# New instruction orders for a six-layer transformer pipeline, and X loaded in three parts

**Profiler page.** One profiled execution on the slowest core, in us unless ns is written; L12 is line 12 of the kernel. 1 busy time (PEld: TensorE's weight loads), 2 busy tenths in 40 slices (PEclk: granted clock), 3 DMA queues, 4 the chain that ended last, 5 costly groups with the idle time before them and its releaser, 6 DMA issues.

```text
span 1636.2 us, 66314 instructions
## 1 busy us (share of the span) xinstructions
PE 1510.4 (92%) x26320; PEld 1300.5 (79%) x26320; DVE 1362.6 (83%) x2362; ACT 1393.7 (85%) x2646; POOL 1250.8 (76%) x1214
## 2 busy tenths in 40 slices
PE   5789999999999999999999999999999999999996
PEld 4678878888888878787878888887878888888885
DVE  5699888888888888888888888888888888889872
ACT  3578988899889889888988889898889888888986
POOL 5488878778887877787878778877878787777761
PEclk9899999999999999999999999999999999999997
DMA  5111111121121121121121121121112111111110
GB/s 144 46 41 48 45 31 46 33 83 45 34 64 38 45 73 45 32 68 35 45 77 40 33 64 48 36 66 48 46 33 69 43 37 40 36 45 34 48 46 22
DMA packets 91725, 79.83 MB, mean 49 GB/s; under 512 B 65690, under 2 KB 79006, under 8 KB 90654
## 3 DMA queue, kind: packets, MB, share of 16 engines
q1 hardware_dynamic: 90558, 75.34, 17.1%
q10 hardware_dynamic: 864, 0.26, 0.1%
HBM read 17.91 MB, written 1.05 MB: 12 GB/s over the span
## 4 chain that ended last, share of the span: by engine, by line
PE 64%; ACT 17%; issue 12%; DVE 5%; POOL 1%; DMA 0%; ACTq 0%; SPq 0%; DVEq 0%; POOLq 0%
PE bank L1064 53%; PE bank L1174 7%; ACT pz L680 4%; DVE parts L885 4%; PE bank L1209 3%; ACT sq L618 3%; ACT L607 2%; ACT L702 1%; ACT ot L687 1%; ACT gt L702 1%; ACT kt L642 1%; ACT es L672 1%; PE bank L1243 1%; ACT w_hi L591 0%; PE bank L1144 0%
## 5 line engine op out<-in xcount | busy, mean ns | idle before, releaser
L452 POOL TENSOR_TENSOR rot<-parts 128x512 f32<-128x512 f32 x384 | 491.9, 1287 | 133.4 <-DVE parts L885 131.0
L885 DVE TENSOR_TENSOR parts<-bank,rtab 128x1024 f32<-128x1024 f32 x384 | 459.2, 1207 | 118.2 <-ACT sq L618 118.1
L463 POOL TENSOR_TENSOR rot<-rot,rnorm 128x512 f32<-128x512 f32 x384 | 396.5, 1044 | 19.6 <-DVE rnorm L911 19.6
L469 POOL TENSOR_TENSOR es<-es,r 128x512 f32<-128x512 f32 x192 | 200.2, 1043 | 134.8 <-DVE r L937 134.8
L895 DVE TENSOR_REDUCE n<-sq 128x8 f32<-128x512 f32 x384 | 255.6, 678 | 33.9 <-ACT sq L618 32.7
L1064 PE MATMUL bank<-w_hi,x_hi 128*128 128x512 f32 x576 | 277.2, 481 | 2.9 <-DVE parts L885 1.8
L618 ACT ACTIVATE sq<-bank 128x512 f32<-128x512 f32 x384 | 229.1, 597 | 34.6 <-PE bank L1064 25.7
L1174 PE MATMUL bank<-ident,rot 128*128 128x128 f32 x1536 | 230.9, 273 | 4.6 <-POOL rot L463 3.9
L680 ACT ACTIVATE pz<-bank 64x512 f32<-64x512 f32 x384 | 226.3, 589 | 9.4 <-PE bank L1209 6.7
L1064 PE MATMUL bank<-w_lo,x_hi 128*128 128x512 f32 x576 | 229.9, 399 | 0.0
L1064 PE MATMUL bank<-w_hi,x_lo 128*128 128x512 f32 x576 | 229.3, 398 | 0.1
(11 more groups left out here) (87 smaller groups left out, 2817.1 us busy)
## 6 DMA issues: line engine op xcount, KB each, us to landing
vb<-v SPq DMA_DIRECT2D x96, 384.0 KB, 3.6
w_new<-in_Wqkv SPq DMA_DIRECT2D x6, 1536.0 KB, 8.2
vb<-v SPq DMA_DIRECT2D x48, 128.0 KB, 2.3
w_o<-in_Wo SPq DMA_DIRECT2D x6, 512.0 KB
xin<-x_tok SPq DMA_DIRECT2D x48, 64.0 KB, 2.5
xs<-x_tok SPq DMA_DIRECT2D x48, 64.0 KB, 2.1
xin<-x_tok SPq DMA_DIRECT2D x48, 56.0 KB, 2.9
xs<-x_tok SPq DMA_DIRECT2D x48, 56.0 KB, 2.1
```

The costliest lines, as they stand in the source:

```text
L452: g.tensor_tensor(rot[:, i * CH:(i + 1) * CH].rearrange(halves, z=2, c=HD), parts[:, b:b + CH].rearrange(halves, z=2, c=HD), parts[:, b + ...
L463: g.tensor_tensor(c, c, over(r, CHH, DH), ALU.mult).then_inc(s_sc[i], 1)
L469: g.tensor_tensor(e, e, over(r8[:, (u % 2) * PAIRS:(u % 2 + 1) * PAIRS], PAIRS, DH), ALU.mult)\
L885: d.tensor_tensor(parts[:, b:b + 2 * CH].rearrange("p (w h c) -> p w h c", w=2, c=DH), heads(bank[QK_BANK[i]][:, :]).unsqueeze(1).to_broad ...
```

**Timings so far.**

| | before |
|---|---|
| time, median of 3 runs (lowest to highest) | 1632.88 us (1631.48 to 1635.65) |
| the profiled execution: its time, its span | 1638.37 us, 1636.2 us |
| mean granted TensorE clock | 0.987 |
| TensorE matmul busy | 1510.4 us (92%) |
| TensorE weight load busy | 1300.5 us (79%) |
| ScalarE busy | 1393.7 us (85%) |
| VectorE busy | 1362.6 us (83%) |
| GpSimd busy | 1250.8 us (76%) |
| HBM read, written | 17.91 MB, 1.05 MB |
| chain that ended last | PE 64%, ACT 17%, issue 12%, DVE 5%, POOL 1% |

**Computes.**

```python
xn = _layernorm(x)
x = x + _L0_attn_ref(xn, ...) + _L0_ffn_ref(xn, ...)
# _L0_ffn_ref: 6 layers, 16 heads of 64, windows of 32 tokens
def attn_layer(x, Wqkv, qs, ksc, Wo):
    q, k, v = split(x @ Wqkv)                 # 128 -> 3 * 1024
    q, k = l2norm(q) * qs, l2norm(k) * ksc
    q, k = rotary(q, scale), rotary(k, 1 / scale)
    out = local_attention(q, k, v)            # own window and the one before
    return out @ Wo                           # 1024 -> 128
def ffn_layer(x, g, bln, W1, b1, W2, b2):
    hg = (layernorm(x) * g + bln) @ W1 + b1
    a, gate = split(hg)                       # 341 each
    return a * gelu(gate) @ W2 + b2
for i in range(6):
    x = attn_layer(shift_tokens(x), ...) + x
    x = ffn_layer(shift_tokens(x), ...) + x
```

**Change tried.** The kernel computes the same with the same arithmetic. Three things differ.

1. TensorE, ScalarE, VectorE and GpSimd run the pieces of one pipeline iteration in new orders, with new PSUM bank tables and the `freed` waits that go with them. The pieces themselves are the same code. The matmuls of a score group moved into a function of their own, which `scores` calls once for all heads.
2. X is loaded in three parts (sequence 0; 1 and 2; 3 to 7) where it was two (0; 1 to 7), and the layer-norm statistics and powers are done part by part.
3. The memsets of `vb`, `pz` and `ht` go from GpSimd to VectorE, and those left on GpSimd stand before its first power; ScalarE runs one small Exp before its first piece.

The tables, the load and the prologue (moved lines only):

```diff
-QK_BANK, T_BANK = (2, 5, 0, 2, 1, 3, 2, 3), (4, 1, 4, 1, 3, 4, 5, 0)
-V_BANK, P_BANK, O_BANK = (5, 2, 5, 2), (0, 0, 4, 1), (4, 0, 4, 0)
-S_BANK, W_BANK, H_BANK = ((6, 7), (6, 7)), (5, 5), (3, 3, 1)
-XIN_BANK, N_BANK, D_BANK = 4, 1, 2
-LAST_N2, LAST_SC = (3, 7), (3, 6)
+PARTS = ((0, 1), (1, 3), (3, SEQS))
+QK_BANK, T_BANK = (1, 3, 0, 5, 6, 5, 2, 3), (4, 5, 0, 6, 2, 3, 2, 7)
+V_BANK, P_BANK, O_BANK = (5, 4, 4, 1), (0, 4, 2, 7), (0, 7, 0, 4)
+S_BANK, W_BANK, H_BANK = ((6, 1), (7, 6)), (3, 3), (4, 1, 1)
+XIN_BANK, N_BANK, D_BANK = 1, 2, 1
+LAST_N2, LAST_SC = (3, 7), (3, 5)
...
-            sp.dma_start(tok[:, 1:], X4[:, 1:]).then_inc(s_x[1], 16)
+            for k, (a, b) in enumerate(PARTS):
+                if k:
+                    sp.dma_start(tok[:, a:b], X4[:, a:b]).then_inc(s_x[k], 16)
...
+            g.memset(kt[:, :], 0.0)
+            g.memset(xin[:, :], 0.0)
+            g.memset(xs[:, :], 0.0).then_inc(s_zero, 1)
...
-            first_powers(0, TILES, 2 * TILES)
-            g.memset(vb[:, :], 0.0)
-            first_powers(TILES, (SEQS - 1) * TILES, 2 * SEQS * TILES)
-            g.memset(xin[:, :], 0.0)
-            g.memset(xs[:, :], 0.0)
-            g.memset(ht[:, :], 1.0)
-            g.memset(pz[:, :], 0.0)
-            g.memset(kt[:, :], 0.0).then_inc(s_zero, 1)
+            for i in range(len(PARTS)):
+                first_powers(i)
...
+            a.activation(as2[:, :], ident[:, 0:TILES], ACT.Exp)
...
+            d.memset(vb[:, :], 0.0)
+
+            def first_moments(i):
+                a, b = TILES * PARTS[i][0], TILES * PARTS[i][1]
+                dve.wait_ge(s_x[i], 16)
+                for k in range(a, b):
+                    d.bn_stats(st0[:, k * 6:(k + 1) * 6], acc[:, k * P:(k + 1) * P]).then_inc(s_l0, 1)
+                dve.wait_ge(s_l0, a + b)
+                for k in range(a, b):
+                    d.bn_aggr(mv0[:, k * 2:(k + 1) * 2], st0[:, k * 6:(k + 1) * 6]).then_inc(s_l0, 1)
+
+            first_moments(0)
+            d.memset(pz[:, :], 0.0)
+            d.memset(ht[:, :], 1.0)
...
+            for i in range(1, len(PARTS)):
+                first_moments(i)
             dve.wait_ge(s_first, 16 * NFIRST)
-            dve.wait_ge(s_l0p, 2)
             for s in range(-1, SEQS + 1):
+                for i in range(1, len(PARTS)):
+                    if s + 2 == PARTS[i][0]:
+                        dve.wait_ge(s_l0p, i + 1)
                 first_attention(s)
```

The order on TensorE (each piece's guard `if live(...)` and its `freed` waits are cut from this diff):

```diff
             def iteration(n):
-        turn_p(n - 3, 3)
-        hidden(n - 5, 1)
-        project_out(n - 3, 0)
+        values(n - 3, 3)
         values(n - 3, 2)
-        project(n - 1, 4)
-        turn_qk(n - 2, 4)
+        turn_qk(n - 2, 5)
+        project_v(n - 2, 3)
         project_v(n - 2, 2)
-        turn_qk(n - 2, 7)
         project(n - 1, 5)
-        turn_qk(n - 2, 5)
-        project_v(n - 2, 3)
-        turn_qk(n - 2, 6)
-        take_in(n)
-        values(n - 3, 3)
         scores(n - 2, 1)
         hidden(n - 5, 2)
+        project(n - 1, 6)
         turn_p(n - 2, 0)
-        project(n - 1, 6)
         project_out(n - 3, 1)
+        take_in(n)
+        turn_qk(n - 1, 0)
         turn_qk(n - 1, 1)
         project(n - 1, 7)
-        turn_qk(n - 1, 0)
+        down(n - 5)
+        turn_qk(n - 1, 2)
+        turn_p(n - 2, 1)
+        project(n, 0)
-        down(n - 5)
         turn_normal(n - 4)
+        values(n - 2, 0)
+        values(n - 2, 1)
+        turn_qk(n - 1, 3)
+        project_v(n - 1, 1)
+        project(n, 1)
+        project(n, 2)
         project_v(n - 1, 0)
-        project(n, 0)
-        turn_qk(n - 1, 2)
-        turn_p(n - 2, 1)
-        turn_qk(n - 1, 3)
-        values(n - 2, 0)
-        values(n - 2, 1)
         scores(n - 1, 0)
         hidden(n - 4, 0)
-        project(n, 1)
-        project_v(n - 1, 1)
+        project(n, 3)
         turn_p(n - 2, 2)
-        project(n, 2)
-        project(n, 3)
+        turn_p(n - 2, 3)
+        project_out(n - 2, 0)
+        turn_qk(n - 1, 6)
+        project(n, 4)
+        hidden(n - 4, 1)
+        turn_qk(n - 1, 7)
+        turn_qk(n - 1, 4)
```

More of the change, by code:

```diff
@@ L375, in iteration @@
                 if live(n - 2):
+                    copy_v0(n - 2)
+                if live(n - 4):
+                    load_xs(n - 4)
+                if live(n - 2):
                     copy_v1(n - 2)
[L377 to L380, removed]
                 if live(n - 5):
@@ L492, in iteration @@
                 if live(n - 2):
-                    scale(n - 2, 7)
+                    scale(n - 2, 6)
+                    scale(n - 2, 4)
+                    scale(n - 2, 5)
                 if live(n - 1):
@@ L707, in iteration @@
             def iteration(n):
+                if live(n - 5):
+                    gelu(n - 5, 0)
                 if live(n - 1):
-                    square(n - 1, 2)
+                    square(n - 1, 3)
                 if live(n - 3):
+                    take_p(n - 3, 2)
                     take_p(n - 3, 3)
+                if live(n - 2):
+                    take_qk(n - 2, 6)
+                if live(n - 1):
+                    square(n - 1, 4)
+                    guard(n - 1, 0)
                 if live(n - 5):
@@ L719, in iteration @@
                 if live(n - 3):
-                    take_o(n - 3, 2)
+                    take_o(n - 3, 3)
+                if live(n - 2):
+                    exps(n - 2, 1)
                 if live(n - 1):
-                    square(n - 1, 4)
+                    first_root(n - 1, 0)
+                    half_square(n - 1, 0)
                 if live(n - 2):
+                    take_qk(n - 2, 7)
+                    take_qk(n - 2, 5)
                     take_qk(n - 2, 4)
+                    copy_v(n - 2, 3)
                 if live(n - 1):
-                    guard(n - 1, 0)
-                    logarithm(n - 1, 0)
+                    square(n - 1, 5)
                 if live(n - 2):
                     copy_v(n - 2, 2)
[L730 to L743, removed]
-                if live(n - 3):
[L745 to L749, removed]
+                if live(n - 3):
+                    take_o(n - 3, 2)
                 if live(n - 5):
@@ L752, in iteration @@
                     exp_and_log()
+                if live(n - 1):
+                    square(n - 1, 6)
                 if live(n - 2):
                     take_p(n - 2, 0)
+                if live(n):
+                    take_x(n)
                 if live(n - 1):
-                    square(n - 1, 6)
-                    take_qk(n - 1, 1)
+                    take_qk(n - 1, 0)
                 if live(n - 2):
@@ L772, in iteration @@
                 if live(n - 1):
-                    take_qk(n - 1, 3)
+                    take_qk(n - 1, 1)
                     guard(n - 1, 1)
-                    copy_v(n - 1, 0)
+                if live(n):
+                    square(n, 0)
+                if live(n - 1):
                     logarithm(n - 1, 1)
                     first_root(n - 1, 1)
+                if live(n - 2):
+                    exps(n - 2, 3)
+                if live(n - 1):
                     half_square(n - 1, 1)
                 if live(n - 2):
-                    exps(n - 2, 3)
                     take_o(n - 2, 0)
[L782 to L785, removed]
+                if live(n - 1):
+                    take_qk(n - 1, 3)
                 if live(n):
@@ L789, in iteration @@
                     copy_v(n - 1, 1)
+                if live(n - 4):
+                    affine(n - 4)
+                if live(n):
+                    next_hi(n)
+                if live(n - 1):
+                    copy_v(n - 1, 0)
                 if live(n - 2):
-                    take_p(n - 2, 2)
+                    take_o(n - 2, 1)
+                if live(n):
+                    square(n, 2)
             for n in range(STEPS + DEEP):
@@ L859, in _ @@
             first_normalise(0)
-            dve.wait_ge(s_l0, SEQS * TILES + TILES)
-            for k in range(TILES, SEQS * TILES):
-                d.bn_aggr(mv0[:, k * 2:(k + 1) * 2], st0[:, k * 6:(k + 1) * 6]).then_inc(s_l0, 1)
+            for i in range(1, len(PARTS)):
+                first_moments(i)
             dve.wait_ge(s_first, 16 * NFIRST)
-            dve.wait_ge(s_l0p, 2)
             for s in range(-1, SEQS + 1):
+                for i in range(1, len(PARTS)):
+                    if s + 2 == PARTS[i][0]:
+                        dve.wait_ge(s_l0p, i + 1)
                 first_attention(s)
-                if s == 1:
+                if s == 2:
                     dve.wait_ge(s_late, 16 * NLATE)
@@ L974, in iteration @@
             def iteration(n):
[L975 to L979, removed]
+                if live(n - 3):
+                    middle(n - 3, 0)
                 if live(n - 5):
                     gated(n - 5, 1)
+                if live(n - 4):
+                    stats(n - 4)
                 if live(n - 1):
```

(156 more changed lines are left out.)

167 lines of the change are left out of this document (44 added, 123 removed).

**Estimate beforehand.** TensorE was taken to set the pace in the steady stretch. From 1632.9 us, 23 us for issue gaps and 6 us for the prologue were subtracted and 5 us for new waits added: about 1609 us, range 1583 to 1637.

**After the run.** New time over old: 0.9616, so faster.

| | before | after |
|---|---|---|
| time, median (lowest to highest) | 1634.22 us (1631.48 to 1635.65) | 1571.07 us (1566.98 to 1575.57) |
| the profiled execution's span | 1636.2 us | 1573.5 us |
| mean granted TensorE clock | 0.987 | 0.985 |
| TensorE matmul, weight load busy | 92%, 79% | 95%, 82% |
| ScalarE, VectorE, GpSimd busy | 85%, 83%, 76% | 88%, 84%, 79% |

The kernel became faster: the ratio is 0.9616, 95% interval 0.958 to 0.9652, some 63 us.

The account below looks back on a forecast made before the run.

Parts of the forecast that it names:

- the wait on VectorE I expect to stay or to move, and I charge 5 us: TensorE's wait for VectorE, 20.8 us in 1250 us, stays or moves; 5 us is added for new waits.
- The matmuls are the same, so the orders can only win or lose waits: On TensorE in the steady stretch: new orders change only waits, of which a step loses about 1.6 us.
- The issue gap is the instruction stream running dry; long pieces between `values` and the scores remove 40 to 50% of it, 23 us: TensorE's issue gaps in score groups: long pieces in front remove 40 to 50% of 44.3 us, scaled up: 23 us.
- The prologue gives 6 us: Prologue: the second sequence no longer waits for 14 tiles' statistics (2.80 us) or a 5.34 us normalisation; gain 6 us.
- A step lasts 30.7 us: Steady stretch, where TensorE sets the pace: a step of the old kernel lasts about 30.7 us.
- the drain is unchanged: End of the kernel: the last 35 us drain by dependencies and stay unchanged.
- The strongest other way: TensorE: issue gaps recur at fixed stream distances, 0.5 us new waits per step: about 1651 us; slower had chance 0.15.

**Why the prediction was right in direction and too small in size.**

The kernel went from 1634.2 to 1571.1 us; the forecast was 1609 us with a floor of 1583 us.

**The main cause.** Most of the 63 us comes from taking one chain between three engines out of TensorE's way. In the old order ScalarE first did a 1.20 us copy of probabilities (`take_p(0)`) behind a table load of 1.28 us, then the square of Q/K product 6; VectorE, idle for 1.72 us in the step looked at, could rotate and free that product's PSUM bank only after the square, and TensorE stood still before its down product in every step (39 waits in the 39 steps of 1250 us). The new order has the square first. With that swap alone in the old kernel, 1630.1 us became 1591.4 us (ratio 0.9756, 0.9728 to 0.9784), 39 of the 63 us, and the wait left the trace. That the same swap acts alike inside the full new order was not run by itself; its trace shows no such wait.

**The step that failed: "the wait on VectorE I expect to stay or to move, and I charge 5 us".** This was TensorE's wait for VectorE's rotate. It was in the list of TensorE's waits, 20.8 us in 1250 us, and I gave it no chance to go because the other engines were 79 to 89% busy. High busy shares say nothing on whether an order can be improved; the question was what stood in front of the releaser. ScalarE's timeline had the answer: a square, which VectorE and TensorE needed, behind a copy that nobody needed yet. The term was +5 us in my sum and -39 us in the run of the swap.

**"The matmuls are the same, so the orders can only win or lose waits": right, but the waits were sized too small.** A list of idle times takes the gap between modelled busy times. One stall listed with 0.46 us stretched the distance between the starts of two neighbours from about 0.4 to 1.05 us. The swap removed a wait of 0.5 us a step and shortened the average step by 0.91 us (30.74 to 29.83 us between the profiled executions; 0.82 us by the timed ones). In the same way a score group with a listed gap of 1.21 us took 3.07 us where an undisturbed one takes 1.61 us.

**"The issue gap is the instruction stream running dry; long pieces between `values` and the scores remove 40 to 50% of it, 23 us": the cause was right and is now shown, the share was too high.** The forecast scaled the issue gaps in TensorE's list of waits, 44.3 us between 250 and 1500 us, to the whole pipeline. In the same list they fell to 29.8 us, by a third, which is 17 us on that scale; their number halved, from 44 to 22. The instructions arrive in packets of 16,384 bytes, 256 instructions each. A packet starts 1.0 to 1.2 us (median) after TensorE has entered a block, and TensorE resumes about 1.4 us after it lands; of the 41 blocks that the old kernel used up in under 3.0 us, 39 ended in a stall. With filler instructions that kept every score group clear of the boundaries, the new kernel took 1533.6 us and had no issue gap longer than 0.3 us from 250 to 1500 us; with the same fillers a quarter of a block away, it took 1586.4 us and had 34. That the new orders, and not chance positions, spare the groups is read from the two traces and was not run by itself: of the groups that begin 32 to 119 instructions behind a boundary all 25 were stretched before and none of 24 after. In the new kernel as it is, 14 of 80 groups are stretched where it was 42 of 78, and their mean fell from 2.29 to 1.93 us: 0.72 us for the two of a step. Some stalls only moved behind the group, into the feed-forward's first products (`hidden`), so that the net is smaller. An estimate: the stretch before was at least 1.36 us a step (2.29 less 1.61, twice), and after it is 0.82 us (29.61 less 28.79 us, the average step with clear positions), 0.5 us a step or 25 us in all. That is the size of the forecast, but the timed runs leave less for it, as the end of this section shows.

The Trainium skill, "Runtime: NRT & Kernel Launch", Instruction fetch mechanics, has the same unit: refills of 16 KiB, 256 instructions, streamed while the engine runs. By that section the crossing is mostly hidden; here it is hidden behind products and transposes and costs up to 2.2 us where 272 instructions are used up in 1.61 us, and the measurement decides.

**"The prologue gives 6 us": right in kind, too small.** With the prologue alone changed, the old kernel went from 1630.1 to 1621.2 us; with the old prologue put back alone, the new kernel lost 7.5 us. I had counted the second sequence's delays only. The first sequence gained too: TensorE's first piece started at 8.76 instead of 12.73 us, and the second sequence's transposes at 12.64 instead of 22.07 us.

**"A step lasts 30.7 us" and "the drain is unchanged".** The first is the average with the drain in it; a full step took 32.0 us, and no term of the sum hangs on it. The stretch from the last step's first score group to the end was 6.8 us shorter in the profiled executions, 3.4 us of it with the new prologue alone.

**The strongest other way, stalls that recur wherever the pieces stand and 0.5 us of new waits in each step, did not occur.** Its first half is true in part, as the gaps do recur at fixed distances in the stream, one possible stall every 256 instructions; but a boundary costs nothing where the engine is slow. Its second half, new waits of 0.5 us a step, is not in the trace.

**What stays open.** The swap (0.91 us a step) and the estimate for the gaps (0.5 us) add up to more than the 1.13 us that the average step shrank; some 0.3 us a step seem to be given back. The timed runs say the same less sharply: the whole change took 3.8% off the time, the swap alone 2.4% and the prologue alone 0.6%. What remains for everything else in the orders, the gaps included, is 0.8%, some 14 us, and the three intervals together leave about 8 us either way. Two candidates, neither run by itself. A product now stands before each score group, and its last matmul and the first mask matmul start 0.44 us apart on average, where it was 0.15 us behind a `values` matmul. And the clock stood at its lower level for 13.7 instead of 3.4 us between 250 and 1500 us, each time within 1.4 us of an issue gap of 1.9 to 2.1 us: an estimate is at most 5 us, half of the 10.3 us more. The fillers have a price of their own, which was not measured apart.

**What to carry to other kernels.**

When TensorE waits for a bank, follow the releaser back through its engine's queue and the next one's, and ask which piece there could wait: moving the piece that suffers made the old kernel 27 us slower, while swapping two neighbours two engines upstream made it 39 us faster. Size a stall by the distance between starts against an undisturbed repeat of the same pieces, not by the idle time in a list. Where hundreds of very small instructions stand together, number the stream and look where the blocks of 256 fall: 19 filler instructions a step, placed by such a count, made the new kernel 37 us faster still.

**What the runs showed of the hardware that was not expected.**

- The refill of TensorE's instructions runs only about one block ahead: there are 214 packets for 54,864 instructions, which fill 214.3 blocks; a packet starts 1.0 to 1.2 us (median) after a block has been entered; and between the landing of a packet and the next matmul 1.2 to 1.7 us pass, in all 231 stalls at a block boundary that seven traces show from 250 to 1500 us.
- A long stall may also cost clock. In these stretches of the seven traces the granted clock fell to the lower level nine times, each time within 1.4 us of the end of an issue gap of 1.9 to 2.2 us; seven other gaps of 1.8 to 2.1 us had no such fall. In the three traces without a fall there is none of these gaps (clear positions), one, or two.
- Added instructions can shorten a kernel: with 1024 more of them (67,341 against 66,317 in the profile) it took 1533.6 instead of 1571.1 us.
- VectorE's normalisation of two tiles took 5.34 us while GpSimd ran five memsets, from 16.50 to 21.87 us, and 0.57 us in the kernel after, where it did not fall beside them.
